# Alternating the two halves of the output partitions in eight small fp32 matmuls

**Profiler page.** The page is one execution under the profiler, slowest core; times in us unless marked ns, Lnnn a source line. Parts: engine busy times, 40 slices in busy tenths (PEclk is TensorE's granted clock), DMA queues, the critical chain, the costliest instruction groups (busy, mean ns, idle before and its releaser), DMA issues.

```text
span 2823.4 us, 50067 instructions
## 1 busy us (share of the span) xinstructions
PE 2538.1 (90%) x21104; PEld 1333.3 (47%) x21104; DVE 2233.1 (79%) x2820; ACT 798.2 (28%) x903; POOL 612.6 (22%) x485
## 2 busy tenths in 40 slices
PE   1469999999999999999999999999999999999995
PEld 0135545445544545454454545554454554445553
DVE  6878888787878878787887778878777887878775
ACT  4632323222222222232323222222223232222321
POOL 3331312222122222212222131222213122221200
PEclk9789999999999999999999999999999999999997
DMA  4200000000000000000000000000000000000000
GB/s 200 99 4 19 19 19 11 19 19 9 19 19 19 11 9 26 12 19 19 19 11 9 26 11 19 11 19 19 9 27 11 19 11 19 19 9 19 16 9 16
DMA packets 20933, 63.42 MB, mean 22 GB/s; under 512 B 2817, under 2 KB 11137, under 8 KB 19585
## 3 DMA queue, kind: packets, MB, share of 16 engines
q1 hardware_dynamic: 18432, 51.89, 4.9%
q0 software_dynamic: 2304, 8.39, 0.9%
HBM read 32.75 MB, written 27.53 MB: 21 GB/s over the span
## 4 chain that ended last, share of the span: by engine, by line
DVE 42%; PE 36%; issue 14%; ACT 7%; POOL 1%; DVEq 0%; DMA 0%; POOLq 0%; ACTq 0%
PE pj L881 23%; DVE area L512 17%; DVE area L500 5%; PE ps_s L924 4%; PE ps_c L941 4%; DVE area L493 2%; DVE area L662 2%; DVE area L649 2%; DVE smax L647 2%; DVE ssum L651 2%; ACT area L824 2%; PE ps_t L875 2%; ACT area L784 2%; ACT area L831 2%; PE pj L980 1%
## 5 line engine op out<-in xcount | busy, mean ns | idle before, releaser
L881 PE MATMUL pj<-area 128*128 128x512 f16 x9216 | 2051.6, 381 | 122.7 <-DVE area L500 91.7
L881 PEld LDWEIGHTS pj<-area 128*128 128x128 f16 x9216 | 886.0, 98 | 1194.4 <-DVE area L500 110.1
L512 DVE TENSOR_TENSOR area<-area 32x1024 f16<-32x1024 f32 x384 | 592.9, 1544 | 4.7
L336 POOL TENSOR_TENSOR area<-area,srec 128x1024 f32<-128x1024 f32 x48 | 135.3, 2819 | 1324.5 <-DVE srec L655 1324.5
L789 ACT ACTIVATE area<-area 32x1024 f16<-32x1024 f32 x384 | 403.1, 1050 | 7.0
L500 DVE STREAM_TRANSPOSE area<-pj 128x512 f32<-128x512 f32 x288 | 307.0, 1067 | 86.0 <-PE pj L881 83.6
L293 POOL TENSOR_SCALAR rs<-mv 128x1 f32<-128x1 f32 x96 | 53.5, 557 | 742.1 <-DVE mv L484 742.0
L784 ACT ACTIVATE area<-ps_t 128x1024 f16<-128x1024 f32 x96 | 98.2, 1023 | 348.4 <-PE ps_t L875 347.3
L834 ACT ACTIVATE area<-area 128x1024 f16<-128x1024 f32 x47 | 49.7, 1057 | 499.3 <-DVE area L505 499.3
L505 DVE SCALAR_TENSOR_TENSOR area<-area,biasT 128x1024 f32<-128x1024 f32 x144 | 177.1, 1230 | 5.2
L924 PE MATMUL ps_s<-area 128*128 128x32 f16 x4608 | 124.0, 178 | 37.7 <-issue 37.7
(11 more groups left out here) (147 smaller groups left out, 1795.4 us busy)
## 6 DMA issues: line engine op xcount, KB each, us to landing
out_rows<-area SPq DMA_DIRECT2D x48, 512.0 KB, 2.7
area<-in_wq SPq DMA_DIRECT2D x2, 2048.0 KB, 12.6
area<-in_wk SPq DMA_DIRECT2D x2, 2048.0 KB, 21.9
area<-in_wv SPq DMA_DIRECT2D x2, 2048.0 KB, 30.9
area<-in_craw SPq DMA_DIRECT2D x32, 128.0 KB, 2.1
area<-in_wb SPq DMA_DIRECT2D x2, 2048.0 KB, 10.2
power_tables<-area SPq DMA_DIRECT2D x1, 2304.0 KB, 6.9
area<-power_tables SPq DMA_DIRECT2D x32, 72.0 KB, 2.0
```

Of the source, the lines that this page charges most:

```text
L336: g.tensor_tensor(out=p3, in0=p3, in1=srec[:, :, None].broadcast_to([P, 32, 32]), op=ALU.mult)\
L512: ins = v.tensor_tensor(diag[q, 1, :, q], src[q, :].rearrange("p (t b) -> p t b", b=32), diag[q, 0, :, q], ALU.subtract)
L881: ins = t.matmul(dst, xT[:, x, k, :], w[:, k, y, HALF * half:HALF * (half + 1)], start=(k == 0 and a == 0), stop=(stop and k == KC - 1 and ...
```

**Starting point.**

| | before |
|---|---|
| time, median of 3 runs (lowest to highest) | 2818.72 us (2818.58 to 2823.94) |
| span of the profiled execution | 2823.4 us |
| TensorE matmul busy | 2538.1 us, 90% |
| VectorE busy | 2233.1 us, 79% |
| ScalarE, GpSimd busy | 798.2 us (28%), 612.6 us (22%) |
| chain of work that ended last | VectorE 42%, TensorE 36%, issue 14%, ScalarE 7% |
| line 867 (the eight products) | 512 matmul records in all, 16 for each of 32 `tokgen` |

**Task.**

```python
A = exp(A_abslog + 1j * A_phase); dtA = log(A)          # (H=64, N=64)
Cc = (C[..., 0] + 1j * C[..., 1]) * (A - 1.0) / dtA
K = exp(dtA[:, :, None] * arange(1024))                 # (H, N, L)
h_tok = 2.0 * einsum('chn,hnl->chl', Cc, K).real        # (64, 64, 1024)
h = concatenate([h_tok, table[x_txt]], axis=1)          # (64, 96, 1024)
h = h + attn(layernorm(h))
h = h + ffn(layernorm(h))
```

**Change tried.** The two loops around the eight matmuls change places. Before, four products of output partitions 0 to 63 were followed by four of partitions 64 to 127; after, the two halves take turns. The same products are formed from the same operands into the same places, and the increment of the semaphore stays on the last one.

```diff
             def tokgen(q):
 
                 pe.wait_ge(S["sv_done"], q + 1)
-                for r in range(2):
-                    for i4 in range(NI):
+                for i4 in range(NI):
+                    for r in range(2):
                         ins = t.matmul(ps_t[64 * r:64 * r + 64, 256 * i4:256 * i4 + 256],
                                        s_mat[:, (r * NI + i4) * NCH:(r * NI + i4 + 1) * NCH],
                                        v_mat[:, 256 * r:256 * r + 256], start=True, stop=True)
```

**Effect.** The edit cost 0.83% of the run time.

The changed kernel takes 2844.84 us (median; 2840.16 to 2849.85), the kernel before, on the same chip, 2819.74 us (2818.58 to 2823.94). The ratio is 1.0083, with an interval of 1.0065 to 1.0100: slower by 0.8%. The profiled execution has a span of 2846.1 us, against 2823.4 us before.

The account below looks back on a forecast made before the run. VectorE's own queue, whose transpose frees the projection buffer, was taken to set the pace, not TensorE. About 44 us of saved TensorE time would become waiting, summing to about zero: 2819 us, between 2814 and 2845.

Parts of the forecast that it names:

- the saved time would not lie on the path: At the eight products: about 44 us of TensorE time over 31 steps would go, none of it on the path.
- the two halves would overlap: In the eight products: with full overlap of the two output-partition halves, 2.86 us become 1.43 us.
- The sum of about zero: Whole kernel: earlier projections only lengthen TensorE's wait for VectorE, so about no change; within 0.2% had chance 0.57.
- grown waits: TensorE's waits ahead of the fourth projection unit: from 1.77 to 3.20 us, from 1.18 to about 2.6 us.
- The strongest way to the other side: Fourth projection unit: clock falls behind waits of 2.6 to 3.2 us in half of 31 steps, 2845 us; slower 0.36.

**Why the prediction was right on the work and wrong on the likeliest outcome.**

The main cause of the outcome, 2844.84 us instead of 2819.74 us, is TensorE's clock. Behind the eight products TensorE runs three projection units and then waits for VectorE, whose transpose frees the buffer of the fourth. The alternating order made the eight products faster, 1.95 us instead of 2.86 us, and by that lengthened this wait from 1.77 to 2.68 us (in the steps just behind the loop's branch, where TensorE first stalls for about 3 us, from at most 1.77 to at most 2.50 us). Behind a wait of 2.68 us the granted clock fell to 0.58 over the first 3.44 us of the fourth unit, and that unit, which is on the path, took 7.04 us instead of 5.35 us. Of the 29 such units in the loop and just ahead of it 17 were slowed, by 27.9 us in sum. With the wait merely split in two by six matmuls of the third unit, and the alternation kept, the kernel took 2819.35 us, the time of the kernel before (ratio 1.0002).

- **That the saved time would not lie on the path: right.** VectorE's transpose of the second unit, which releases the fourth, started 19.2 us after the products began in both kernels. The wait grew by just what the products lost, 0.91 us.
- **That the two halves would overlap: right, but the saving too large.** The forecast let full overlap halve the products, from 2.86 to 1.43 us; measured were 1.95 us. The products' busy time in all fell from 105.6 to 72.7 us. The Trainium skill, "TensorEngine Tiling (Array Packing)", "Key Properties", says that different tiles can load weights and multiply in parallel; the trace bears it out in kind, 1.95 us instead of 2.86 us, but not as a halving. The forecast took the 2.86 us as free of overlap and wrote that no row showed any yet; the trace before showed it in part, with four matmul records under way where the two halves meet and two elsewhere. In the new order four are under way nearly throughout, so the overlap came, but the old order left less to save.
- **The sum of about zero, and 2819 us as the likeliest: wrong by 25 us.** The sum put the clock at nothing, with the argument that waits of 1.77 us were followed by full pace and that a fall would need nearly complete overlap. That step failed. With 0.91 us saved of the 1.43 us forecast the waits reached 2.17 to 2.70 us, and 17 of 22 waits in that range were followed by a slowed unit. The trace before even held a row between the harmless 1.77 us and the harmful 2.92 us, and the forecast did not use it: in the first step, ahead of the loop, a wait of 2.51 us was followed by a fourth unit of 7.04 us, with a granted clock of 0.62 over its first 3.38 us. The forecast's own grown waits, 2.6 to 3.2 us, were all longer than that.

```profile
193.22 7.04 PE L881 MATMUL pj<-area 128*128 128x512 f16 x24 [2.51 <-DVE area L500]
```

- **The strongest way to the other side: it is what happened, in mechanism and size.** The forecast priced one fall at 1.7 us from the windows behind the loop's branch, and falls in half of 31 steps at 2845 us. Measured were 1.69 us for a whole fall, 17 steps and 2844.84 us. The price came from rows and was right. That half of the steps would fall was a guess that no row backed, so the nearly exact time is luck: the time lies 0.16 us below the upper end of the stated range, and two of its four executions lie above it (2848.46 and 2849.85 us). With the row of 2.51 us counted, 0.36 for slower against 0.57 for no change was hard to defend.
- **The order of the products as such is not to blame.** With three of the eight products left out in the old order, so that they took 1.94 us, the kernel did less work and took 2851.45 us, with the same slowed units behind the same waits.
- **What stays open.** Among equal waits of 2.68 to 2.70 us 11 of 16 were followed by a fall and 5 were not; behind the loop's branch the waits split by length (none of seven up to 2.10 us, all six from 2.17 us), but there a longer wait also means that the clock came back sooner from the stall before. The wait of 2.51 us in the first step was followed by a slowed unit in both kernels, and by one of 5.35 us when four of the products were formed twice. So the length of a wait alone does not settle it, and what else does was not tried. The Trainium skill, "TensorE: Matmul & The Clock Gate", "Why this matters for your kernels", advises against gaps of idle TensorE of over about 3 us between bursts; here 17 of 22 gaps of 2.17 to 2.70 us were enough, and the measurement decides.

**What to carry to other kernels.**

Where a fast engine waits for a slower one, making it faster lengthens its wait; on TensorE, look at what the clock does behind that wait before calling the sum zero. List the waits by length, those of the first steps too, and see in the same trace how long the harmless and the harmful ones are; where the new wait is as long as one that did harm, put a price on the fall in the sum. If the wait can't be avoided, keep some of the matmuls at hand back into it: holding back six of 24 took the kernel from 2844.84 to 2819.35 us. That is the time of the kernel before and no better: the faster products themselves gained nothing here.

**What the runs showed of the hardware beyond that.**

Eight fp32 products of 128 x 64 by 128 x 256 took 2.86 us with the four of one half of the output partitions in a row and 1.95 us with the halves in turn, at full clock. And instructions put into idle time need not be free: eight fp32 transposes (1.04 us), put into an idle stretch of TensorE in two of three steps, brought a second stall of 0.3 to 1.1 us behind each branch of the loop, 26 "issue" waits instead of 13. In the old order the kernel went from 2819.63 to 2842.48 us with them. What that stall waits for the profile does not show.
